# Later turns, an earlier dense part, a split last store, and scatters without pauses, in a graph network with experts

### What is the reference?

```python
norm = dinv[row] * dinv[col]
h = x
for l in range(N_LAYERS):          # 5
    edge_fea = jnp.concatenate([edge_attr[:, 3:] @ ew1[l], edge_attr[:, 0:3] @ ew2[l]], axis=-1)
    msg = norm[:, None] * (h[row] + edge_fea)
    agg = jax.ops.segment_sum(msg, col, num_segments=n)
    h = jax.nn.relu(jnp.concatenate([h, agg], axis=1) @ mlp_w[l] + mlp_b[l])
    mu = h.mean(axis=0)
    var = h.var(axis=0)
    h = (h - mu) * jax.lax.rsqrt(var + BN_EPS) * bn_g[l] + bn_b[l]
    if l != N_LAYERS - 1:
        h = jax.nn.relu(h)
```

### What does the change do?

The pauses (a memset of 128x960 before every fourth scatter) and their buffer are gone. In the layers, four of the seven turns of a unit come at the sixth tile of their dense part and not at the first; the third part of the unit's last dense tile is summed before the groups of the last gathered tile and not after them, and loaded sooner; the store of the last unit is split into two steps, the first for the slots 0 to 3.

```diff
--- before.py
+++ after.py
@@ -39,8 +39,6 @@
 WIN = 19
 EWIN = 20
 LAGS = 4
-REST_W = 960
-BURST = 4
 
 
 def build(nc, x, src, dst, attr, mlp_w, mlp_b, ew1, ew2, bn_g, bn_b,
@@ -142,6 +140,14 @@
                 yield slice(2, 7, 2), FIRST_D + ND, 3
             else:
                 yield slice(u * US, u * US + 7, 2), ND + u * 4, 4
+
+        def store_steps():
+
+            for u in range(UN - 1):
+                yield u * US + US, list(tile_runs(u))
+            a, t, g = (UN - 1) * US, FIRST_D + (UN - 1) * 3, ND + (UN - 1) * 4
+            yield a + 4, [(slice(a + 1, a + 4, 2), t, 2), (slice(a, a + 4, 2), g, 2)]
+            yield a + 7, [(slice(a + 5, a + 6), t + 2, 1), (slice(a + 4, a + 7, 2), g + 2, 2)]
 
         def slot_of_tile(t):
 
@@ -256,9 +262,6 @@
                 flat, a = feat_t[:, 0, ND * WIN:NP - 2 * WS].bitcast(BF16), a - SPLIT_AT
             return flat[:, a:a + ND * LAGS * j].rearrange("p (i n) -> p i n", i=ND)
         trash = sb("trash", [P, 1])
-        idle = sb("idle", [P, REST_W])
-        rested = sem("rested")
-        rests = [0]
         ones_col = sb("ones_col", [P, P], BF16)
         clashes = sb("clashes", [P, ND])
         clashes_b = sb("clashes_b", [P, ND], BF16)
@@ -432,18 +435,9 @@
             for t in range(NT - 1, NT + rest):
                 body(t, t % 2)
 
-        def rest(pool):
-
-            rests[0] += 1
-            if rests[0] > 1:
-                pool.wait_ge(rested, rests[0] - 1)
-            pool.memset(idle[:], 0.0).then_inc(rested, 1)
-
         def scatter_round(pool, j):
 
             for i in range(ND):
-                if (j * ND + i) % BURST == BURST - 1:
-                    rest(pool)
                 if i % QT == 0:
                     n = 16 * min(QT, ND - i)
                     if j == 0:
@@ -1132,7 +1126,7 @@
         row_turned = sem("row_turned")
         row_taken = sem("row_taken")
         rows_stored = sem("rows_stored")
-        ROW_STORES = sum(2 * len(list(tile_runs(u))) for u in range(UN))
+        ROW_STORES = sum(2 * len(runs) for _, runs in store_steps())
 
         def placed(engine, kind, a, b, slot):
 
@@ -1189,10 +1183,10 @@
                     gated(sp)
                     load_w1(sp, l + 1)
 
-                    for u in range(UN):
-                        sp.wait_ge(rows_lo, l * NPAIR + (u * US + US + 1) // 2 + 4)
+                    for slots_done, runs in store_steps():
+                        sp.wait_ge(rows_lo, l * NPAIR + (slots_done + 1) // 2 + 4)
                         gated(sp)
-                        for slots, first_tile, n in tile_runs(u):
+                        for slots, first_tile, n in runs:
                             to = rows[first_tile * P:(first_tile + n) * P, :].rearrange("(t p) d -> p t d", p=P)
                             sp.dma_start(to[:, :, 0:2 * D], high_parts[:, slots, :]).then_inc(rows_stored, 16)
                             sp.dma_start(to[:, :, 2 * D:HW], low_parts[:, slots, :]).then_inc(rows_stored, 16)
@@ -1354,9 +1348,9 @@
                         load(u, 2, 0)
                         inner(u * 3 + (NG + 2))
                         load(u, 2, 1)
+                        load(u, 2, 2)
                         inner(u * 4 + 3)
                         keep(u, 1)
-                        load(u, 2, 2)
                         load(u, 2, 3)
                         border()
 
@@ -1959,28 +1953,28 @@
                     def unit(u, head):
                         dense_sums(u, 0, 0, () if head else {0: lambda: turn(u - 1, 5)})
                         inner(u * 4, 0)
-                        dense_sums(u, 0, 1, () if head else {0: lambda: turn(u - 1, 6)})
+                        dense_sums(u, 0, 1, () if head else {5: lambda: turn(u - 1, 6)})
                         if head and not first:
                             pe.wait_ge(edge_v_set, l)
                             gated(pe)
                         border(u, 0, 0, 1)
                         dense_sums(u, 0, 2, {1: lambda: mix(u, 0, 0), 5: lambda: mix(u, 0, 1)})
                         light_or_heavy(u * 3 + NG, 1)
-                        dense_sums(u, 0, 3, {0: lambda: turn(u, 0)})
+                        dense_sums(u, 0, 3, {5: lambda: turn(u, 0)})
                         inner(u * 4 + 1, 1)
                         dense_sums(u, 1, 0, {0: lambda: turn(u, 1)})
                         border(u, 2, 1, 0)
                         dense_sums(u, 1, 1)
                         light_or_heavy(u * 3 + (NG + 1), 0)
-                        dense_sums(u, 1, 2, {0: lambda: turn(u, 2)})
+                        dense_sums(u, 1, 2, {5: lambda: turn(u, 2)})
                         inner(u * 4 + 2, 0)
                         dense_sums(u, 1, 3)
                         border(u, 4, 0, 1)
                         dense_sums(u, 2, 0, {0: lambda: turn(u, 3), 8: lambda: mix(u, 1, 0), 11: lambda: mix(u, 1, 1)})
                         light_or_heavy(u * 3 + (NG + 2), 1)
-                        dense_sums(u, 2, 1, {0: lambda: turn(u, 4)})
+                        dense_sums(u, 2, 1, {5: lambda: turn(u, 4)})
+                        dense_sums(u, 2, 2)
                         inner(u * 4 + 3, 1)
-                        dense_sums(u, 2, 2)
                         dense_sums(u, 2, 3)
                         border(u, 6, 1, 0)
```

### What did one profiled run look like?

How to read it: one execution, slowest core, us unless ns; L and a number is a source line. 1 busy time by engine, 2 the same in 40 slices (tenths; PEclk the granted TensorE clock), 3 DMA queues, 4 the chain that set the end, 5 groups by cost and what they waited for, 6 DMA issues and landing times. The chain is left out here.

```text
span 6846.6 us, 114300 instructions
## 1 busy us (share of the span) xinstructions
PE 5094.0 (74%) x28673; PEld 3410.8 (50%) x28958; DVE 2048.7 (30%) x4409; ACT 1071.1 (16%) x2670; POOL 3213.2 (47%) x3312
## 2 busy tenths in 40 slices
PE   1335477777767887687876787876787869999997
PEld 0223355555534444444444444453444448888876
DVE  7735433333422222322223222232222252000012
ACT  1524200000200000200002000020000032222221
POOL 2878744444355555455554555545555505000014
PEclk9965688888988999898997898988988979999999
DMA  7045144444455555555555555555555532111113
GB/s 262 0 75 177 46 132 137 125 132 133 125 158 158 157 157 147 154 156 151 159 160 145 158 157 155 154 140 163 159 154 153 157 93 71 46 58 58 47 47 93
DMA packets 447910, 874.82 MB, mean 128 GB/s; under 512 B 115730, under 2 KB 261016, under 8 KB 444746
## 3 DMA queue, kind: packets, MB, share of 16 engines
q0 software_dynamic: 184544, 526.38, 27.5%
q10 hardware_dynamic: 97068, 178.12, 8.8%
q1 hardware_dynamic: 166078, 167.82, 7.9%
HBM read 725.48 MB, written 146.57 MB: 127 GB/s over the span
## 5 line engine op out<-in xcount | busy, mean ns | idle before, releaser
L1238 POOL DMA_INDIRECT sets<-rows,index x2480 | 2353.8, 949 | 2030.6 <-issue 702.9
L1930 PE MATMUL bank<-resid,arena 128*128 128x512 bf16 x3920 | 1395.1, 398 | 101.7 <-issue 100.6
L1931 PE MATMUL bank<-sets,arena 128*128 128x256 bf16 x4116 | 1166.7, 283 | 98.7 <-issue 90.2
L1859 PE MATMUL bank<-sets,row_out 128*128 x2348 | 866.6, 405 | 294.3 <-issue 216.2
L1860 PE MATMUL bank<-sets,row_out 128*128 x2432 | 698.5, 287 | 108.6 <-issue 101.6
L1930 PEld LDWEIGHTS bank<-resid,arena 128*128 128x128 bf16 x4116 | 420.9, 102 | 636.7 <-issue 233.6
L2269 PE MATMUL bank<-sets,arena 128*128 128x256 f32 x2480 | 629.2, 386 | 56.9 <-issue 25.4
L453 POOL DMA_INDIRECT dense<-sets x399 | 472.0, 1183 | 222.2 <-issue 106.3
L1268 ACT ACTIVATE index<-arena x620 | 127.3, 205 | 2859.4 <-issue 1387.5
L1560 DVE TENSOR_SCALAR summed<-bank,dinv 128x256 f32<-128x256 f32 x196 | 94.5, 482 | 1588.8 <-remote 1015.6
L1859 PEld LDWEIGHTS bank<-sets,row_out 128*128 x2432 | 245.6, 101 | 612.8 <-issue 397.6
(11 more groups left out here) (400 smaller groups left out, 5651.9 us busy)
## 6 DMA issues: line engine op xcount, KB each, us to landing
arena<-dense ACTq DMA_DIRECT2D x315, 384.0 KB
arena<-dense ACTq DMA_DIRECT2D x105, 416.0 KB
sets<-rows,index POOLq DMA_INDIRECT x2480
dense<-arena SPq DMA_DIRECT2D x21, 1568.0 KB, 20.9
rows<-resid SPq DMA_DIRECT2D x40, 384.0 KB, 2.6
rows<-resid SPq DMA_DIRECT2D x30, 512.0 KB, 3.9
expert_in<-zero SPq DMA_DIRECT2D x14, 1024.0 KB
expert_out<-zero SPq DMA_DIRECT2D x14, 1024.0 KB
```

The source lines that it names most:

```text
L1238: pool.indirect_dma_start(got0_words[:, j, 0:W0 // 2] if first else got[:, j, :], None, rows0 if first else rows, bass.IndirectOffsetOnAxi ...
L1859: pe.matmul(to[:, 0:2 * D], ones, rows_here[:, a:a + 2 * D], start=start, stop=False)
L1930: pe.matmul(bank[:, 5, 0:2 * D], cells, high_parts[:, s, :], start=t == 0, stop=False)
L1931: mm = pe.matmul(bank[:, 5, D:2 * D], cells, low_parts[:, s, :], start=False, stop=False)
```

### What were the times without the change?

| | |
|---|---|
| time, median of 3 (lowest, highest) | 6908.76 us (6907.02, 6922.07) |
| the profiled execution's own time, its span | 6848.26 us, 6846.6 us |
| TensorE matmul busy | 5094.0 us (74%) |
| GpSimd busy | 3213.2 us (47%) |
| VectorE busy | 2048.7 us (30%) |
| ScalarE busy | 1071.1 us (16%) |

### What was expected?

It took GpSimd to bound the first block, with VectorE's chain and the look-ups limiting the gains after, and TensorE the layers. 6908.76 - 70 (prologue, kept of 80) - 40 (layers) = 6799 us, range 6735 to 6890.

### Faster or slower?

Run time went up by 1.8%.

The changed kernel takes 7030.27 us (median of 10, 6951.77 to 7047.80) against 6887.82 us of the kernel before (median of 10, 6865.89 to 6942.49): ratio 1.0177, 95% interval 1.0133 to 1.0222, so about 120 to 140 us slower. The profiled execution after has a span of 7021.3 us, granted clock 0.873.

A forecast was written before the change was run, and what follows sets the result against it.

The forecast's parts named there:

- no backlog: Prologue: DMA share of 0.02 while only scatters move data, read as queues not backed up, so GpSimd's rate is its own.
- 43 us of gain in these two blocks: Second and third block: pauses out save 17 of 25 us and some 26 of 56 us, before look-ups bind.
- The strongest way to slower: Prologue: without pauses scatters stall in their queue, each of 399 takes 0.3 us more, about 6989 us; slower given 0.13.
- The first block: Prologue, first block: TensorE's counting ends well before 330 us while GpSimd goes on, so all 37 us come off.
- The layers: Layers: TensorE waits for VectorE's sums before turns; moving four of seven turns saves 71 us, of which 40 kept.

### Why was the prediction wrong?

The forecast was 6799 us, 110 us faster; the kernel became about 120 to 140 us slower (7030.27 against 6887.82 us, ratio 1.0177).

- **The main cause.** The prologue scatters cells in three blocks, with a barrier after each. In the second and third block, scatters that follow each other without pauses (a memset of 0.92 us before every fourth), one per 1.27 to 1.28 us, slow the instruction streams of the other engines. A register MOVE of ScalarE went from 29 to 691 ns, ScalarE needed 165 us to issue window loads that it had issued in 33, and the look-ups started at 713.2 and not at 527.0 us. From the start of the second block to layer 0 it took 608.9 and not 459.0 us. Shown by experiment: the changed kernel with all pauses back takes 6756.86 us, and with the pauses of the first block alone 6905.36 us on the same chip, so taking out those of the second and third block costs 148.5 us. With these 68 pauses in and only the first 31 out, it took 6735.87 us and MOVE was at 29 ns.
- **The step that failed** was to read a DMA share of 0.02 beside the scatters as "no backlog", to take the scatters' rate as GpSimd's own affair, and so to count 43 us of gain in these two blocks (17 and 26) with all other work at its old speed. The second block took 28 us more instead and the third 122 us. The scatters did become faster, as said: 80 in 100 us where there had been 73 instructions with about 58 scatters in them. Their queue took little of the DMA engines' time (1.5%). But the other engines' work had been independent of GpSimd only at the old rate. In the second block the roles were even exchanged: GpSimd was to be the one that the others wait for, and it waited 58.0 us at the barrier for them, before 7.8. The profile before held a small sign of the stall: of SyncE's 21 register MOVEs beside the third block's scatters the median took 29 ns, the longest 701:

```profile
L1203 SPq MOVE sets<-in_edge_attr_dram x21: 3/29/701, 487.0 to 514.0; - x21
```

- **The strongest way to slower**, scatters that stall in their own queue for about 6989 us, came near in size and was wrong in kind: in the two blocks that lost the time the scatters went faster, and the others stalled.
- **The first block** was to gain 37 us. There are two rhythms of GpSimd beside VectorE's counting step of 3.08 us: two scatters of 1.16 and 1.31 us in a step, or one of 2.77 us. In the fast rhythm, taking out the 31 pauses lets the second block begin at 319.7 and not at 346.5 us, 27 us gained, so the reasoning held there in the main. In the slow one it begins at 377.2 us without pauses and at 388.5 with them, 11 us gained. The profiled execution after was in the slow rhythm, the one before in the fast; which it is was not predicted, and what decides it is not known. That two of the ten times after (6951.77 and 6952.85 us) lie 57 us and more under the other eight (7010.49 to 7047.80) fits the 57.5 us between 377.2 and 319.7, but no trace of such an execution was taken, and one more execution, not among the ten, took 6975.34 us, between the two groups. The Trainium skill says in SBUF — State Buffer, Who interferes with whom, that VectorE and GpSimd share one pair of ports, held for a whole instruction by the one that came first; it names for this VectorE's two-port modes, and VectorE instructions with two inputs in SBUF beside a GpSimd instruction that reads SBUF. The trace fits this in that a scatter beside VectorE can take 2.77 us where one alone takes 0.96; it does not show the port. By the same section ScalarE never waits for another engine at these ports; a MOVE of ScalarE that takes 691 ns shows that in the later blocks something holds it up that this rule does not cover.
- **The layers** were to gain 40 us by the later turns, because TensorE's waits for VectorE before turns would shrink; the other two edits were left out as a few microseconds. How much the layers gained is not shown. With all pauses back, the kernel took 6756.86 us against 6809.80 (51 us by the ratio, 0.9925); with the turns put back early as well, on another chip, the ratio was 0.9971. That would give roughly 31 us to the turns and 20 to the other two edits. But the two profiles, before and after, give the layers 5 us (4691.3 and 4686.5 us from the first dense step to the last turn). The kernel before may also run mostly in the slow rhythm of the first block, which with the pauses in costs some 42 us (388.5 against 346.5) and would account for most of the 51. So the size of the term may be right by luck. Its reason is not borne out: the waits went from 74.5 + 34.9 = 109.4 us before to 62.5 + 86.3 = 148.8 us after, and were 110.0 to 163.6 us in the five further traces with later turns. (The 74.5 is the whole of layer 0, which the prediction had put at some 90.)
- **The sum** of the parts, if the kernel before ran in the fast rhythm: 148.5 - 21 - 51 is 76 us slower with the first block fast after the change, too, and some 57 us more, 133 us, with it slow. If the kernel before ran in the slow rhythm as well: 148.5 - 11 for the first block - 5 for the layers, 132 us. The medians give 142 us and the ratio 122, so the measured time does not decide between the last two.

What stays open is what the instruction streams share with GpSimd's scatters. It is not the scatters' transfers as the profile counts them, and a break in the sequence does not lift it: a memset of 0.11 us before every fourth scatter left the time from block 2 to layer 0 at 608.3 us, and four full pauses before every sixteenth brought it down to 487.6, where one full pause before every fourth had given 455.9. The rate below which the others are safe was not looked for, but the runs bound it: one scatter per 1.39 us held them up (third block, the memset of 0.11 us before every fourth), one per 1.54 us (second block of the kernel before) and one per 1.57 us without any pause (first block with its 31 pauses out, fast rhythm) did not, as far as the blocks' times show.

### What carries over to other kernels?

A filler instruction on a busy engine may be there for the others: before taking it out, ask what runs beside it, and time the stage and not the engine. A low DMA share does not show that a stream of small DMAs is harmless; look at the length of the plainest instructions (a register MOVE) on the other engines, with the stream on and off, and at the longest as well as the median. Compare stages by the first start of a line in each, and check the profiled execution's place among its kernel's times before reading a difference of less than a per cent from two traces.

### What did the runs show of the hardware that was not expected?

- With GpSimd issuing indirect scatters back to back (one per 1.27 us), MOVE, register and DMA-issuing instructions of ScalarE took 0.70 us each in the median, a MOVE before 0.03; on ScalarE this set in some 9 us, about eight scatters, after the start of the third block. It did not appear on ScalarE at one scatter per 1.67 us with a pause before every fourth, and appeared now and then at the same mean rate in runs of sixteen.
- The scatters beside VectorE's counting lock into one of two rhythms, 1.54 or 3.08 us per scatter without pauses. Two profiled kernels with the same first block, without pauses, were in different ones: 2.77 us a scatter in one, 1.16 and 1.31 us in the other.
